# Transposes of a tile placed singly between its products instead of in runs

## The chip, the cores and the metric

One core of a Trainium2 chip runs the kernel. The time is the device time of one execution in microseconds. Three executions of the kernel before took 886.3, 887.34 and 889.62 us; the median, 887.34 us, is the time before.

## The reference

The input x has 8 x 1024 tokens of 256 values. A block in the manner of a state-space layer is added to it, and then a mixture of experts:

```python
x = x + attn(layernorm(x))      # delta = softplus(x @ W1.T + b1); Bm, Cm: 16 wide
                                # y = sum_n Cm * x * delta * Bm
logits = layernorm(x) @ router  # 8 experts, the best 2 of each token, their softmax weights
gating, up = x @ Wg[e], x @ Wu[e]          # 256 -> 512
down = (silu(gating) * up) @ Wd[e]         # 512 -> 256
x = x + sum over the 2 experts of weight * down
```

All values are float32. The kernel computes an expert's output only for tokens that were routed to it.

## The kernel before

The tokens are handled in 32 pairs of 128-token columns. For each pair the first half of the kernel is done (layer norm, the products z, softplus, residual, second norm, logits, ranking of the experts), and each token's row is scattered into a DRAM array sorted by expert. From this array 135 tiles of 128 rows are read, each belonging to one expert, and an indirect DMA with addition puts the weighted result into the output.

For precision each fp32 operand of the expert products is split into a high and a low part, and a product is the sum high*low + high*high + low*high. So gate has 2 chunks x 3 products of 512 columns, up the same, and down 4 chunks x 3 products of 256 columns.

One tile k goes through these steps. SP loads its rows into xg (L391). TensorE transposes them in two pieces into PSUM, xbank, a part of hx (transpose_x, L1292). ScalarE writes the high part (high_x, L702), VectorE the low part (low_x, L1047). TensorE does gate and up (gate_up, L1304). ScalarE writes silu(gate) into h (L707), VectorE multiplies h by up (fuse, L1054). TensorE transposes h in four pieces into hbank, another bank of hx (transpose_h, L1316). ScalarE writes the high part (high_h, L712), VectorE the low part (low_h, L1058). TensorE does down into ybank (L1323): four products of high and low weights, and then eight alternating, high with high and low with high. ScalarE scales ybank into yt (scale_y, L727), and POOL adds it to the output (L532).

There is one h, one hbank, one xbank, one gate bank and one up bank; xg, xg_t and yt have two buffers. Each engine has its order written out by hand, and semaphores count tiles. The waits that matter here are these. Silu of tile k waits for gate_done of tile k and for th_done of tile k-1, as it overwrites h (L705, L706). Gate of tile k waits for act_done of tile k-1, up for h_done of tile k-1 (L1308). Transpose_h of tile k waits for hl_done of tile k-1 and h_done of tile k. Down of tile k waits for hl_done of tile k, for y_ready of tile k-1 and for its high weights. High_h of tile k waits for th_done of tile k and for down_done of tile k-1. SP's load of tile k waits for tx_done of tile k-2 or more, its load of weights for down_done.

The loop over turns t has the phase i = t % 4; four turns share one pair step s. On TensorE a turn holds, in order: transpose_h(t-1); down(t-2); the z products where i = 0; transpose_x(t+2); ranking where i = 1, four transposes of the second norm's rows where i = 2, logits and four transposes of the first norm where i = 3; and gate_up(t+1). On ScalarE it holds high_h(t-1), scale_y(t-2), high_x(t+2), the pair's work (where i = 0 the whole softplus with its exponentials and table loads), and silu(t+1). After silu of a turn with i = 3 stands a table load (L811). On VectorE it holds fuse(t), low_h(t-1) and low_x(t+2), with the pair's small instructions between them. The pair's work on TensorE ends in steps: the z products after turn 103, all of it after turn 111.

Of the kernel before, what the change touches and what calls it, by code (L numbers as in the profile page):

```python
# [4 lines left out]
P = 128  # L5
D = 256
DC = D // P
# [8 lines left out]
FC = F // P  # L16
# [9 lines left out]
TILES = TOP_K * TOKENS // P + E - 1  # L26
# [15 lines left out]
def moe_program(nc, x_in, wz_in, bz_in, router_in, gate_up_in, down_in, out):  # L42
# [13 lines left out]
    def place(name, shape, dt):  # L56
        size = 1
        for s in shape[1:]:
            size *= s
        size *= 2 if dt == bf16 else 4  # L60
        t = nc.alloc_sbuf_tensor_at(name, shape, dt, offset=at[0])
        at[0] += -(-size // 32) * 32
        return t

    ident = place("ident", [P, P], f32)
# [5 lines left out]
    start = at[0]  # L71
# [6 lines left out]
    start = at[0]  # L78
# [5 lines left out]
    start = at[0]  # L84
    xg_t = place("xg_t", [P, 2, 2, DC, P], f32r)
# [4 lines left out]
    h = place("h", [P, F], f32)  # L90
# [13 lines left out]
    xg = place("xg", [P, 2, ROW], f32)  # L104
# [63 lines left out]
    with ctx:  # L168
        def sem(name):
            return ctx.enter_context(nc.semaphore(name))  # L170
# [6 lines left out]
        hbank, xbank, ybank = hx[:, 0], hx[:, 1, 0:D], ybank2[:, 0:D]  # L177
# [109 lines left out]
        tx_done = sem("tx_done")  # L287
        xh_done = sem("xh_done")
        xl_done = sem("xl_done")
# [3 lines left out]
        h_done = sem("h_done")  # L293
        th_done = sem("th_done")
        hh_done = sem("hh_done")
        hl_done = sem("hl_done")
# [18 lines left out]
        def need(eng, semaphore, value):  # L315
            if value > 0:
                eng.wait_ge(semaphore, value)
# [17 lines left out]
        def loaded(k):  # L335
            return load_row[k % 2], 16 * (k // 2 + 1)
# [4 lines left out]
        def stages(s):  # L341

            return s + 2 in ALL_PAIRS, s + 1 in ALL_PAIRS, s in ALL_PAIRS, s - 1 in ALL_PAIRS, s - 2 in ALL_PAIRS
# [13 lines left out]
        with nc.Block() as block:  # L357
# [868 lines left out]
            def _(eng):  # L1226
                T = nc.tensor
# [4 lines left out]
                def products(s):  # L1232

                    eng.wait_ge(xt1_done, s + 1)
                    need(eng, z_free, s - 1 if s < FROM else s)
                    for c in range(G):
                        T.matmul(z_of(s)[:, c, 0:NZ], ones_row[:], bz[:], start=True, stop=False,
                                 skip_group_check=True)
                    for c in range(G):
                        for k in range(DC):  # L1240
                            last = T.matmul(z_of(s)[:, c, 0:NZ], xt_of(s)[:, c, k], wz[:, k], start=False,  # L1241
                                            stop=k == DC - 1, skip_group_check=True)
                    last.then_inc(z_done, 1)

                def ranking(s):
                    eng.wait_ge(chose, s - 1)
                    need(eng, counted, s - 2)
                    T.matmul(rank, upper[:], chosen[:], start=True, stop=False, skip_group_check=True)
                    T.matmul(rank[:, 1], ones[:], chosen[:, 0], start=False, stop=True, skip_group_check=True)
                    for c in range(G):  # L1250
                        last = T.matmul(total, ones[:], chosen[:, c], start=c == 0, stop=c == G - 1,
                                        skip_group_check=True)
                    last.then_inc(ranks, 1)

                def second_transposes(s):
                    eng.wait_ge(xn2, G * s)
                    if s < FROM:
                        need(eng, xt2_done, s - 1)
                    else:
                        eng.wait_ge(z_free, min(s + 1, PAIRS))  # L1260
                    p = s - 1
                    for c in range(G):
                        for k in range(DC):
                            last = T.transpose(x2_bank(s)[:, c, k], rows_of(p)[:, c, k * P:(k + 1) * P], ident[:])
                    last.then_inc(t2_done, 1)
# [23 lines left out]
                    for _ in range(n):  # L1289
                        T.matmul(ybank2[:, 0:NZ], ones_row[:], bz[:], start=True, stop=True, skip_group_check=True)  # L1290

                def transpose_x(k):  # L1292
                    eng.wait_ge(*loaded(k))
                    need(eng, xl_done, k)
                    for c in range(DC):
                        last = T.transpose(xbank[:, c * P:(c + 1) * P], xg[:, k % 2, c * P:(c + 1) * P], ident[:])  # L1296
                    last.then_inc(tx_done, 1)

                def expert_of(k):
                    if k % TURNS == 0:  # L1300
                        eng.wait_ge(tabled, table_slot(k))
                    return eng.value_load(table[0:1, 0, k:k + 1], min_val=0, max_val=E - 1)

                def gate_up(k, e):  # L1304
                    hi, lo = (a[:, bass.ds(e, 1), :].rearrange("p a n -> p (a n)") for a in (gate_up_hi, gate_up_lo))
                    eng.wait_ge(xl_done, k + 1)
                    for which, bank, taken, done in ((0, gate, act_done, gate_done), (1, up, h_done, up_done)):
                        need(eng, taken, k)  # L1308
                        for c in range(DC):
                            w = slice((which * DC + c) * F, (which * DC + c + 1) * F)  # L1310
                            T.matmul(bank, xg_t[:, k % 2, 0, c], hi[:, w], start=c == 0, stop=False)  # L1311
                            T.matmul(bank, xg_t[:, k % 2, 0, c], lo[:, w], start=False, stop=False)  # L1312
                            last = T.matmul(bank, xg_t[:, k % 2, 1, c], hi[:, w], start=False, stop=c == DC - 1)  # L1313
                        last.then_inc(done, 1)

                def transpose_h(k):  # L1316
                    need(eng, hl_done, k)
                    eng.wait_ge(h_done, k + 1)
                    for c in range(FC):
                        last = T.transpose(hbank[:, c * P:(c + 1) * P], h[:, c * P:(c + 1) * P], ident[:])  # L1320
                    last.then_inc(th_done, 1)

                def down(k, e):  # L1323
                    lo = down_lo[:, bass.ds(e, 1), :].rearrange("p a n -> p (a n)")
                    hi = dhi[:, k % 2]
                    eng.wait_ge(hl_done, k + 1)
                    need(eng, y_ready, k)
                    for c in range(FC):
                        w = slice(c * D, (c + 1) * D)
                        T.matmul(ybank, ht[:, 0, c], lo[:, w], start=c == 0, stop=False, skip_group_check=True)  # L1330
                    eng.wait_ge(dhi_in[k % 2], 16 * (k // 2 + 1))
                    for c in range(FC):
                        w = slice(c * D, (c + 1) * D)
                        T.matmul(ybank, ht[:, 0, c], hi[:, w], start=False, stop=False, skip_group_check=True)  # L1334
                        last = T.matmul(ybank, ht[:, 1, c], hi[:, w], start=False, stop=c == FC - 1,  # L1335
                                        skip_group_check=True)
                    last.then_inc(down_done, 1)
# [15 lines left out]

                experts = {}
                eng.wait_ge(z_free, FROM)
                transpose_x(0)
                transpose_x(1)
                experts[0] = expert_of(0)
                eng.wait_ge(gu_lo, PIECES * (E - len(on_vector)))
                eng.wait_ge(gu_lo_vector, 2 * len(on_vector))  # L1360
# [6 lines left out]
                for t in range(TILES + 2):  # L1367
                    s, i = FROM + t // TURNS, t % TURNS
                    measures, enters, first, second, third = stages(s)
                    if t + 1 < TILES:  # L1370
                        experts[t + 1] = expert_of(t + 1)
                    if 1 <= t <= TILES:
                        transpose_h(t - 1)
                    if t >= 2:
                        down(t - 2, experts[t - 2])
                    if i == 0 and first:
                        products(s)
                    if t + 2 < TILES:
                        transpose_x(t + 2)
                    if i == 1 and third:  # L1380
                        ranking(s)
                    if i == 2 and second:
                        second_transposes(s)
                    if i == 3:
                        if second:
                            logit(s)
                        if enters:
                            first_transposes(s)
                    if t + 1 < TILES:
                        gate_up(t + 1, experts[t + 1])  # L1390
# [32 lines left out]
```

## Time and profile before

| | |
|---|---|
| median of three executions | 887.34 us |
| profiled execution | 886.0 us |
| its span, first to last instruction | 884.2 us |
| TensorE products, busy | 822.8 us, 93% |
| TensorE weight loads, busy | 725.0 us, 82% |
| VectorE busy | 535.7 us, 61% |
| ScalarE busy | 521.2 us, 59% |
| POOL busy | 416.7 us, 47% |
| chain that ended last: TensorE | 80% |
| mean granted clock of TensorE | 0.967 |

The first 100 us fill the pipeline and split the weights; from then on the tiles run one behind the other. A product's record begins when it is started and ends when its results are out, so the records of products that follow each other overlap, and the distance between two starts is what one costs. The bracket behind an instruction tells how long its engine had been idle and what ended that.

### The profile page before, as it was taken

Reading aid. Unit: us, or ns where it says so; the run is one execution under the profiler, and the core shown is the slowest. Engines: PE = TensorE matmul, PEld = TensorE weight load, DVE = VectorE, ACT = ScalarE, POOL = GpSimd, SP = SyncE. Lnnn points to the kernel's source line nnn. Section 1 sums busy time; section 2 is a strip of 40 time slices with the busy share of each in tenths; the row PEclk is TensorE's granted clock in tenths of the full one; section 3 lists DMA queues with packets and bytes.
Section 4 is the critical chain, followed back from the end, with each engine's and each line's share of the span. In section 5 each row is a group of like instructions: output and inputs, shape, how many; then the busy total and the mean of one; then the engine's idle time right before and its main releaser. Section 6 shows DMA issues by size and latency. Waiting matters only on the chain.

```text
span 884.2 us, 20628 instructions
## 1 busy us (share of the span) xinstructions
PE 822.8 (93%) x5122; PEld 725.0 (82%) x5122; DVE 535.7 (61%) x2115; ACT 521.2 (59%) x1078; POOL 416.7 (47%) x497
## 2 busy tenths in 40 slices
PE   6384799999999999999999999999999999899993
PEld 5374588888888888888888888888888888788882
DVE  4899766666666666666666666666665655443330
ACT  6585566666666666666666666666666654333331
POOL 3668245444544454445544544454444455433332
PEclk9767899999999999999999999999999999999997
DMA  8853467676666777677676777767676677776763
GB/s 324 338 208 128 139 158 190 182 179 183 177 172 176 183 187 185 181 171 184 186 187 175 188 186 176 185 162 187 178 182 175 168 182 175 210 168 161 179 149 68
DMA packets 78082, 160.71 MB, mean 182 GB/s; under 512 B 10259, under 2 KB 45077, under 8 KB 76821
## 3 DMA queue, kind: packets, MB, share of 16 engines
q1 hardware_dynamic: 52388, 124.33, 45.5%
q0 software_dynamic: 25584, 35.08, 22.3%
q8 instruction: 50, 0.82, 0.4%
q14 instruction: 60, 0.48, 0.2%
HBM read 111.46 MB, written 49.00 MB: 181 GB/s over the span
## 4 chain that ended last, share of the span: by engine, by line
PE 80%; DVE 7%; DMA 5%; ACT 3%; issue 2%; POOL 1%; SPq 1%; ACTq 0%; POOLq 0%; DVEq 0%
PE gate L1311 7%; PE ybank L1335 7%; PE ybank L1334 7%; PE ybank L1330 7%; PE gate L1313 6%; PE gate L1312 6%; PE up L1313 6%; PE up L1311 6%; PE up L1312 6%; PE hx L1320 6%; PE z L1241 6%; DMA out<-yt,idw 4%; PE hx L1296 3%; PE routing L1272 2%; PE z L1284 1%
## 5 line engine op out<-in xcount | busy, mean ns | idle before, releaser
L532 POOL DMA_INDIRECT out<-yt,idw x135 | 213.1, 1578 | 382.8 <-ACT yt L727 226.0
L1054 DVE TENSOR_TENSOR h<-h,up 128x512 f32<-128x512 f32 x135 | 92.8, 688 | 214.0 <-ACT h L707 212.2
L707 ACT ACTIVATE h<-gate 128x512 f32<-128x512 f32 x135 | 80.8, 599 | 205.0 <-PE hx L1320 202.5
L547 POOL DMA_INDIRECT sorted_rows<-rows,pos x120 | 118.3, 986 | 41.2 <-issue 41.2
L1335 PE MATMUL ybank<-dhi,ht 128*128 128x256 f32 x540 | 134.5, 282 | 0.0
L1334 PE MATMUL ybank<-dhi,ht 128*128 128x256 f32 x540 | 134.2, 281 | 0.0
L1058 DVE TENSOR_TENSOR ht<-hx,ht 128x512 fp32r<-128x512 f32 x135 | 92.9, 688 | 57.4 <-ACT ht L712 55.6
L712 ACT ACTIVATE ht<-hx 128x512 fp32r<-128x512 f32 x135 | 80.7, 598 | 70.0 <-PE ybank L1335 67.8
L1311 PE MATMUL gate<-gate_up_hi,xg_t 128*128 x270 | 118.2, 438 | 2.8 <-ACT h L707 1.8
L1313 PE MATMUL gate<-gate_up_hi,xg_t 128*128 x270 | 106.6, 395 | 0.0
L1312 PE MATMUL gate<-gate_up_lo,xg_t 128*128 x270 | 106.3, 394 | 0.0
L1313 PE MATMUL up<-gate_up_hi,xg_t 128*128 x270 | 106.0, 393 | 0.0
L1311 PE MATMUL up<-gate_up_hi,xg_t 128*128 x270 | 106.0, 392 | 0.0
L1312 PE MATMUL up<-gate_up_lo,xg_t 128*128 x270 | 105.1, 389 | 0.0
L1334 PEld LDWEIGHTS ybank<-dhi,ht 128*128 128x128 f32 x540 | 101.9, 189 | 0.0
L1335 PEld LDWEIGHTS ybank<-dhi,ht 128*128 128x128 f32 x540 | 101.9, 189 | 0.0
L1330 PE MATMUL ybank<-down_lo,ht 128*128 x540 | 97.1, 301 | 1.6 <-DVE ht L1058 1.6
L1320 PEld LDWEIGHTS hx<-ident,h 128*128 128x128 f32 x540 | 66.8, 140 | 19.3 <-DVE ht L1058 1.7
L1320 PE MATMUL hx<-ident,h 128*128 128x128 f32 x540 | 80.8, 272 | 1.5 <-DVE ht L1058 1.5
L524 POOL COPY idw<-xg 128x9 int32<-128x9 int32 x135 | 70.4, 522 | 10.0 <-DMA xg<-sorted_rows 8.1
L1330 PEld LDWEIGHTS ybank<-down_lo,ht 128*128 128x128 f32 x540 | 72.8, 190 | 1.8 <-issue 1.8
L702 ACT ACTIVATE xg_t<-hx 128x256 fp32r<-128x256 f32 x135 | 52.1, 386 | 25.6 <-PE hx L1296 24.7
(185 smaller groups left out, 1620.5 us busy)
## 6 DMA issues: line engine op xcount, KB each, us to landing
dhi<-down_high SPq DMA_DIRECT2D x135, 512.0 KB, 4.0
xg<-sorted_rows SPq DMA_DIRECT2D x135, 132.5 KB
gate_up_raw<-gate_up_in SPq DMA_DIRECT2D x8, 1024.0 KB, 9.8
x<-x_in SPq DMA_DIRECT2D x27, 256.0 KB, 3.9
out<-x SPq DMA_DIRECT2D x27, 256.0 KB, 4.7
down_raw<-down_in SPq DMA_DIRECT2D x8, 512.0 KB, 9.5
down_high<-dhi SPq DMA_DIRECT2D x8, 512.0 KB, 3.4
out<-yt,idw POOLq DMA_INDIRECT x135, 4.0
```

What stands on the lines that cost most here:

```text
L532: eng.indirect_dma_start(out, bass.IndirectOffsetOnAxis(idw[:, k % 8, 0:1].bitcast(u32), 0), yt[:, k % 2], None, compute_op=ALU.add).then_ ...
L547: eng.indirect_dma_start(sorted_rows, bass.IndirectOffsetOnAxis(pos[:, p % 2, k, c:c + 1], 0), rows_of(p)[:, c, :], None).then_inc(scatter ...
L707: A.activation(h[:], gate, ACT.Silu).then_inc(act_done, 1)
L1054: V.tensor_tensor(h[:], h[:], up, ALU.mult).then_inc(h_done, 1)
L1058: V.tensor_tensor(ht[:, 1].rearrange("p c n -> p (c n)"), hbank, ht[:, 0].rearrange("p c n -> p (c n)").bitcast(f32), ALU.subtract).then_i ...
L1311: T.matmul(bank, xg_t[:, k % 2, 0, c], hi[:, w], start=c == 0, stop=False)
L1312: T.matmul(bank, xg_t[:, k % 2, 0, c], lo[:, w], start=False, stop=False)
L1313: last = T.matmul(bank, xg_t[:, k % 2, 1, c], hi[:, w], start=False, stop=c == DC - 1)
L1320: last = T.transpose(hbank[:, c * P:(c + 1) * P], h[:, c * P:(c + 1) * P], ident[:])
L1330: T.matmul(ybank, ht[:, 0, c], lo[:, w], start=c == 0, stop=False, skip_group_check=True)
L1334: T.matmul(ybank, ht[:, 0, c], hi[:, w], start=False, stop=False, skip_group_check=True)
L1335: last = T.matmul(ybank, ht[:, 1, c], hi[:, w], start=False, stop=c == FC - 1, skip_group_check=True)
```

## The change

The x transposes of tile k+1 are issued inside gate of tile k, each piece behind the first product of a chunk. The h transposes of tile k+1 are issued inside down of tile k, each piece between the two products of a chunk in its second loop. What each transpose waits for, which bank it writes and how often the counters rise stays the same. The first two tiles' x transposes and the first tile's h transposes still stand by themselves.

```diff
-                def transpose_x(k):
-                    eng.wait_ge(*loaded(k))
-                    need(eng, xl_done, k)
-                    for c in range(DC):
-                        last = T.transpose(xbank[:, c * P:(c + 1) * P], xg[:, k % 2, c * P:(c + 1) * P], ident[:])
-                    last.then_inc(tx_done, 1)
+                def transpose_x(k, c):
+                    if c == 0:
+                        eng.wait_ge(*loaded(k))
+                        need(eng, xl_done, k)
+                    last = T.transpose(xbank[:, c * P:(c + 1) * P], xg[:, k % 2, c * P:(c + 1) * P], ident[:])
+                    if c == DC - 1:
+                        last.then_inc(tx_done, 1)
...
-                            T.matmul(bank, xg_t[:, k % 2, 0, c], hi[:, w], start=c == 0, stop=False)
-                            T.matmul(bank, xg_t[:, k % 2, 0, c], lo[:, w], start=False, stop=False)
-                            last = T.matmul(bank, xg_t[:, k % 2, 1, c], hi[:, w], start=False, stop=c == DC - 1)
+                            T.matmul(bank, xg_t[:, k % 2, 0, c], hi[:, w], start=c == 0, stop=False,
+                                     skip_group_check=True)
+                            if which == 0 and 1 <= k and k + 1 < TILES:
+                                transpose_x(k + 1, c)
+                            T.matmul(bank, xg_t[:, k % 2, 0, c], lo[:, w], start=False, stop=False,
+                                     skip_group_check=True)
+                            last = T.matmul(bank, xg_t[:, k % 2, 1, c], hi[:, w], start=False, stop=c == DC - 1,
+                                            skip_group_check=True)
...
-                def transpose_h(k):
-                    need(eng, hl_done, k)
-                    eng.wait_ge(h_done, k + 1)
-                    for c in range(FC):
-                        last = T.transpose(hbank[:, c * P:(c + 1) * P], h[:, c * P:(c + 1) * P], ident[:])
-                    last.then_inc(th_done, 1)
+                def transpose_h(k, c):
+                    if c == 0:
+                        need(eng, hl_done, k)
+                        eng.wait_ge(h_done, k + 1)
+                    last = T.transpose(hbank[:, c * P:(c + 1) * P], h[:, c * P:(c + 1) * P], ident[:])
+                    if c == FC - 1:
+                        last.then_inc(th_done, 1)
...
                         T.matmul(ybank, ht[:, 0, c], hi[:, w], start=False, stop=False, skip_group_check=True)
+                        if k + 1 < TILES:
+                            transpose_h(k + 1, c)
...
-                    if 1 <= t <= TILES:
-                        transpose_h(t - 1)
+                    if t == 1:
+                        for c in range(FC):
+                            transpose_h(0, c)
...
-                    if t + 2 < TILES:
-                        transpose_x(t + 2)
```

## Rows read from the trace of the kernel before

**Rows 1.** The page: busy time and share of TensorE; its granted clock in 40 slices.
```profile
PE 822.8 (93%) x5122; PEld 725.0 (82%) x5122; DVE 535.7 (61%) x2115; ACT 521.2 (59%) x1078; POOL 416.7 (47%) x497
...
PEclk9767899999999999999999999999999999999997
```

**Rows 2.** Waits of TensorE, 300 to 800 us: total, times, longest.
```profile
PE hx L1296 <- DMA xg<-sorted_rows: 3.1, 2, 2.3
PE gate L1311 <- ACT h L707: 0.9, 1, 0.9
```

**Rows 3.** Timeline of TensorE, turns i = 0 and i = 1: start, duration, instruction.
```profile
405.42 0.60 PE L1320 MATMUL hx<-ident,h 128*128 128x128 f32 x4
...
407.28 0.43 PE L1237 MATMUL z<-bz,ones_row 128*128 128x288 f32 x2
...
409.93 0.40 PE L1312 MATMUL gate<-gate_up_lo,xg_t 128*128 x1
410.17 0.40 PE L1313 MATMUL gate<-gate_up_hi,xg_t 128*128 x1
...
414.35 0.38 PE L1296 MATMUL hx<-ident,xg 128*128 128x128 f32 x2
414.57 0.17 PE L1248 MATMUL routing<-chosen,upper 128*128 128x16 bf16 x1
...
415.12 0.39 PE L1312 MATMUL gate<-gate_up_lo,xg_t 128*128 x1
```

**Rows 4.** Timeline of TensorE, turn i = 2.
```profile
419.50 0.38 PE L1296 MATMUL hx<-ident,xg 128*128 128x128 f32 x2
...
420.39 0.40 PE L1312 MATMUL gate<-gate_up_lo,xg_t 128*128 x1
```

**Rows 5.** Timeline of TensorE, turn i = 3.
```profile
401.18 0.38 PE L1296 MATMUL hx<-ident,xg 128*128 128x128 f32 x2
...
402.91 0.40 PE L1312 MATMUL gate<-gate_up_lo,xg_t 128*128 x1
```

**Rows 6.** Timeline of all engines, a turn near the end.
```profile
768.28 0.38 PE L1296 MATMUL hx<-ident,xg 128*128 128x128 f32 x2
...
768.54 0.60 ACT L712 ACTIVATE ht<-hx 128x512 fp32r<-128x512 f32 x1 [0.83 <-PE ybank L1335]
...
768.73 0.40 PE L1312 MATMUL gate<-gate_up_lo,xg_t 128*128 x1
```

**Rows 7.** Timeline of ScalarE in the stretch of rows 3.
```profile
406.11 0.60 ACT L707 ACTIVATE h<-gate 128x512 f32<-128x512 f32 x1 [2.64 <-PE hx L1320]
407.24 1.28 ACT L811 ACT_TABLE_LOAD   x1 [0.53 <-issue]
408.53 0.60 ACT L712 ACTIVATE ht<-hx 128x512 fp32r<-128x512 f32 x1
...
409.90 0.38 ACT L702 ACTIVATE xg_t<-hx 128x256 fp32r<-128x256 f32 x1 [0.40 <-PE hx L1296]
...
413.94 0.60 ACT L707 ACTIVATE h<-gate 128x512 f32<-128x512 f32 x1
```

**Rows 8.** Timeline of TensorE's weight loads, turn i = 1.
```profile
414.35 0.14 PEld L1296 LDWEIGHTS hx<-ident,xg 128*128 128x128 f32 x1
414.46 0.10 PEld L1248 LDWEIGHTS routing<-chosen,upper 128*128 128x128 bf16 x1
414.57 0.10 PEld L1249 LDWEIGHTS routing<-chosen,ones 128*128 128x128 bf16 x1
```

**Rows 9.** Stretches: length; busy of PE, PEld, DVE, ACT, POOL; clock; DMA share, GB/s.
```profile
65.00:71.00 6.00, 3.55 (x25) 2.81 (x24) 5.76 (x16) 5.76 (x14) 5.67 (x6) 0.97 0.60 224
96.00:98.50 2.50, 2.36 (x6) 1.88 (x7) 2.33 (x16) 1.00 (x1) 0.55 (x3) 0.50 0.17 54
110.00:400.00 290.00, 289.94 (x1846) 256.30 (x1845) 185.75 (x797) 187.30 (x391) 136.09 (x158) 1.00 0.70 179
```

**Rows 10.** Timeline of TensorE, first tile's gate products.
```profile
97.16 0.63 PE L1313 MATMUL gate<-gate_up_hi,xg_t 128*128 x1
97.58 0.63 PE L1311 MATMUL gate<-gate_up_hi,xg_t 128*128 x1
```

More of the change, by code:

```diff
@@ L1355, in _ @@
                 eng.wait_ge(z_free, FROM)
-                transpose_x(0)
-                transpose_x(1)
+                for k in range(2):
+                    for c in range(DC):
+                        transpose_x(k, c)
                 experts[0] = expert_of(0)
```

## The prediction

> **What bounds the kernel now.** I read the page's totals and clock line first, then TensorE's waits, then the timeline of four neighbouring turns on TensorE and on ScalarE. TensorE is busy 93% of the span, and its granted clock is at the full level (2.4 GHz) from the sixth slice to the last but one [rows 1]. Between 300 and 800 us it waits three times only, 4.0 us together [rows 2]. So in the steady part every microsecond of TensorE is a microsecond of the kernel, and any wait put in front of TensorE is paid in full unless other TensorE work of the same turn stands in front of it. A turn is one expert tile; four turns (i = 0, 1, 2, 3) also carry one pair of token columns, and the extra work of the pair is different in each.
>
> I call D the moment at which the last down product of a turn gives way to the next instruction, and G the moment at which gate and up's twelve products really begin. The first product after another kind of work is recorded early, so I take G as the start of the second product less one product spacing, 0.23 us (409.93 to 410.17) [rows 3]. From D to G there are today:
> - i = 0: 407.28 to 409.70, 2.42 us, of which 0.22 are the two x transposes, the rest z products [rows 3].
> - i = 1: 414.35 to 414.89, 0.54 us: x transposes and four small routing products [rows 3], and a short wait (below).
> - i = 2: 419.50 to 420.16, 0.66 us: six transposes, two of x and four of the pair's rows, at 0.11 [rows 4].
> - i = 3: 401.18 to 402.68, 1.50 us: x transposes, logit products, four transposes [rows 5].
> - in the turns from 110 on nothing but the x transposes: 768.28 to 768.50, 0.22 us [rows 6].
>
> **What the change does to the order of waits.** There is one buffer h. Silu of tile t writes it (L707) and waits until h of tile t-1 has been transposed (th_done). Today the four h transposes open the turn (405.42), the twelve down products follow, and D is 407.28: 1.86 us, of which the transposes have 0.44 and each down product 0.12. ScalarE does silu under the down products, from 406.11 [rows 3, 7]. Silu (0.60 us) is over at 406.71, before D, and gate's wait for it (L1308, act_done) costs nothing. ScalarE's idle time in front of silu ends with L1320 [rows 7]: it is already waiting for nothing but the transposes. After the change the fourth h transpose stands in front of the very last down product. Its start is at D less one down product (0.12 us) less itself (0.11), so D - 0.23. A record of two transposes lasts 0.38 us and one of four 0.60, so they start 0.11 apart, the last at 405.75, and silu starts 0.36 after that [rows 3, 7]. New silu start: D + 0.14; end D + 0.74. From the end of silu to G it takes 0.35 us where TensorE really waits for it: silu 413.94 + 0.60 = 414.54, G = 414.89 [rows 3, 7]. New earliest G is then D + 1.09 us. The wait that was hidden behind down is now paid wherever the turn has less than 1.09 us of other TensorE work between down and gate.
>
> At the same time the x transposes, which stood there as cover, go into the gate products. They cost the same 0.22 us there, and they end later: the second one starts after four products and one transpose, G + 4 x 0.23 + 0.11 = G + 1.03. ScalarE's high_x (L702), which stands in its queue ahead of the pair's work and of the next silu, moves with it.
>
> **The price of a transpose itself.** In a run they start 0.11 us apart, and the pair of x takes 414.35 to 414.57, again 0.11 each [rows 3]. The question is whether one standing alone is cheaper, as its weight load and the next could hide under long products. The row that speaks is the pair's second transpose: it is followed by a bf16 load that is recorded with 0.10 us against 0.14 for the transpose's own, and the next bf16 load stands 0.11 us later, not sooner: the first routing product, too, starts only 0.11 us after the transpose [rows 3, 8]. A transpose behind a down product already starts at that product's spacing, so there is nothing at its front to gain either. I take 0.11 for each of the six in every turn, wherever they stand: no gain, no loss. Bounds: half of it, 0.055, if only its columns counted (6 x 134 x 0.055 = 44 us less), and 0.02 more for each if every change between fp32 and the rounded type costs something (16 us more); the spacings in front of and behind transposes show no such cost beyond 0.01.
>
> **The sum, turn by turn.** Extra time of a turn = (new G - D) + 0.22 for the x transposes now inside - (old G - D).
> - i = 3: other work is 1.50 - 0.22 = 1.28, over 1.09. Extra 0.
> - i = 0: 2.20, over 1.09. Extra 0. But ScalarE is later: silu ends at D + 0.74 instead of before D, then comes the same 0.53 us of issue and a 1.28 us table load (407.24), and high_h starts at D + 2.56 instead of 408.53 (D + 1.25). High_h and scale_y take it to about D + 3.5. High_x needs the x transposes: G + 1.03 + 0.35 = D + 3.6. From high_x to the next silu ScalarE works without a gap, 409.90 to 413.94, 4.04 us [rows 7]. So silu starts at D + 7.64. DVE's low_h still ends (about D + 3.9) well before the next down at D + 5.18 (the next D, below, less 1.86).
> - i = 1: the next D comes 2.20 + 12 x 0.23 + 0.22 + 1.86 = 7.04 us after the last (today 7.07, 407.28 to 414.35 [rows 3]), so silu starts at this D + 0.60, not at D + 0.14. G = D + 0.6 + 0.60 + 0.35 = D + 1.55. Extra 1.55 + 0.22 - 0.54 = 1.23. If the chain on ScalarE were hidden it would be 1.09 + 0.22 - 0.54 = 0.77.
> - i = 2: 1.09 + 0.22 - 0.66 = 0.65.
> - plain turns: 1.09 + 0.22 - 0.22 = 1.09. Such a turn has 0.22 + 2.76 + 1.86 = 4.84 us today and will have 5.93.
>
> Counts: pairs run fully for turns 1 to 103. 26 turns of i = 1 at 1.23 make 32.0; 26 of i = 2 at 0.65 make 16.9. Turns 104 to 109 have parts of the pair work: two i = 0 without z products at 1.09, two i = 1 taken at 1.0, one i = 2 at 0.65, one i = 3 at 0.2: 5.0. Turns 110 to 133, 24 at 1.09: 26.2. Off goes 1.1, as one of the two waits of the x transposes for their DMA (3.1 us in two places, the longest 2.3) is partly absorbed by a longer turn [rows 2]. The last tiles have no gate behind them; scale_y stands behind silu and comes 0.5 later (my estimate, from silu's end at D + 0.74 against high_h's start 0.26 after D today, 768.54 [rows 6]). Sum: 32.0 + 16.9 + 5.0 + 26.2 - 1.1 + 0.5 = 79.5 us.
>
> The profiled execution took 886.0 us (span 884.2), the median of three runs is 887.34, 1.3 more. 886.0 + 79.5 = 965.5; on the median's footing 966.8. I predict **966 us**.
>
> What else is moved and costs nothing: SP's load of a tile waits for the x transposes of the tile before (tx_done), so issue and use move together by the same 1 us, and turns get longer, not shorter. The load of dhi waits for down_done, two turns ahead of its use. POOL's adds wait for y, and gain slack from longer turns. high_h waits for down_done as before, and then for silu in front of it on ScalarE; its tile is needed a whole gate block later (2.8 us of products).
>
> **Rivals.**
> 1. The forecast, hidden wait becomes paid wait: 0.83. Its own range is 950 to 978 (i = 1 at 0.77 is 12 us less; i = 3 not quite covered, 0.2 x 26, and 0.01 for each transpose are 13 us more).
> 2. The wait comes as forecast, but a lone transpose costs half: 886.0 + 79.5 - 44 = 922 and, if only the gate ones gain, 951. For it: a 0.23 us product has room to hide a load. Against: the 0.11 in front of the bf16 product. Chance 0.07.
> 3. The clock falls. TensorE is idle up to 1.2 us in a turn that was seamless. At the half level (1.2 GHz) products follow about every 0.42 us instead of 0.23, in a stretch whose clock is 0.50 [rows 9, 10]; a plain turn would take about 3.5 us more, and one turn in ten at that level gives 13 x 3.5 = 47 us: 1013. For it: the level did fall in the early part. Against: between 65 and 71 us TensorE was busy 3.55 of 6 us and the mean clock was 0.97 [rows 9], while the plain turn after the change would be busy 5.1 of 5.93. Chance 0.06. By the Trainium skill, same page, Part 4, transposes do not count as busy in the way of products; then today's runs of six (0.66 us, i = 2) would be a danger that the change takes away; the clock held at 1.00 over them [rows 9].
> 4. Not slower: transposes become nearly free. It decides at 79.5 / (6 x 134) = 0.099 us saved of the 0.11 for each. Only if both load and columns vanish under the neighbours would the time be 886 or less (at zero cost 877). One array executes them in order, so I give it 0.02.
> 5. The change does not do what it says, for example the wait of silu is met earlier because th_done counts an earlier tile: the counts in L706 and L1321 say otherwise. Time 886. Chance 0.02.
>
> **Numbers.** Within 0.5% (4.4 us, about what a measurement of this kernel can tell from no change) 0.03 (rival 5 and half of 4), faster 0.01, slower 0.96. The range leaves out the clock case and part of rival 2: 940 to 982.
>
> **What would show it.** TensorE's waits should list gate L1311 <- ACT h L707 with 60 to 70 us in some 75 turns, from nearly none: about 0.8 recorded in plain turns, 0.4 in i = 2, 1.1 to 1.2 in i = 1, none in i = 0 and 3. Plain turns should last 5.93 instead of 4.84; transposes should keep 0.11 behind and in front. A clock line with digits under 9 in the middle would be rival 3; plain turns of 5.6 us rival 2; down products still ending after silu would refute the whole step.

## The result, and the profile after

The changed kernel takes 966.14 us (median of 4 executions, 964.78 to 967.12) against 887.46 us for the one before (4 executions, 886.3 to 889.62). The ratio is 1.0882, 95% interval 1.0857 to 1.0908: slower by 79 us. The prediction was 966 us. The profiled executions are 80.8 us apart in span (965.0 against 884.2), 2 more than the medians: that of before, at 886.0 us, was 1.5 under its median, and that of the change, at 966.76, 0.6 above it.

The page of the profile of the kernel before has this chain by engine:

```profile
PE 80%; DVE 7%; DMA 5%; ACT 3%; issue 2%; POOL 1%; SPq 1%; ACTq 0%; POOLq 0%; DVEq 0%
```

The page of the kernel after: totals, clock, and the chain by engine.

```profile
PE 845.5 (88%) x5122; PEld 730.1 (76%) x5122; DVE 544.8 (56%) x2115; ACT 527.2 (55%) x1078; POOL 416.3 (43%) x497
...
PEclk9675899999999999999999999999999999999998
...
PE 69%; ACT 15%; DVE 7%; issue 5%; ACTq 1%; DMA 1%; POOL 0%; SPq 0%; DVEq 0%; POOLq 0%
```

The number of instructions is that of [rows 1] on every engine, and the clock line has its nines from the sixth slice on as before. What changed is who ends the waits: ScalarE now has 15% of the chain that ended last, where it had 3%, and TensorE 69% instead of 80%.

The waits of TensorE in the kernel after (total in us, times, longest):

```profile
PE gate L1312 <- ACT h L707: 64.5, 81, 2.6
...
PE ybank L1337 <- DVE ht L1058: 3.6, 2, 2.1
...
PE hx L1296 <- DVE xg_t L1047: 1.2, 1, 1.2
```

In the kernel before, gate's wait for silu over the whole trace was

```profile
PE gate L1311 <- ACT h L707: 1.8, 2, 0.9
```

and it is now 64.5 us in 81 turns. The waits of the x transposes for their DMA (3.1 us in [rows 2]) are not in the list any more.

TensorE in the kernel after, first turn i = 1 and then a plain turn (start, duration, instruction):

```profile
415.49 0.27 PE L1326 MATMUL hx<-ident,h 128*128 128x128 f32 x1
415.52 0.36 PE L1344 MATMUL ybank<-dhi,ht 128*128 128x256 f32 x1
415.73 0.18 PE L1248 MATMUL routing<-chosen,upper 128*128 128x16 bf16 x1
...
417.09 0.50 PE L1312 MATMUL gate<-gate_up_hi,xg_t 128*128 x1 [1.11 <-ACT h L707]
417.43 0.27 PE L1296 MATMUL hx<-ident,xg 128*128 128x128 f32 x1
...
801.81 0.28 PE L1341 MATMUL ybank<-dhi,ht 128*128 128x256 f32 x1
801.93 0.27 PE L1326 MATMUL hx<-ident,h 128*128 128x128 f32 x1
801.96 0.36 PE L1344 MATMUL ybank<-dhi,ht 128*128 128x256 f32 x1
803.15 0.50 PE L1312 MATMUL gate<-gate_up_hi,xg_t 128*128 x1 [0.82 <-ACT h L707]
803.48 0.27 PE L1296 MATMUL hx<-ident,xg 128*128 128x128 f32 x1
803.51 0.48 PE L1316 MATMUL gate<-gate_up_lo,xg_t 128*128 x1
803.83 0.40 PE L1318 MATMUL gate<-gate_up_hi,xg_t 128*128 x1
```

ScalarE in the kernel after, in the same two turns and the turn i = 0 ahead of the first:

```profile
408.80 0.60 ACT L707 ACTIVATE h<-gate 128x512 f32<-128x512 f32 x1 [2.81 <-PE hx L1326]
409.45 1.28 ACT L811 ACT_TABLE_LOAD   x1
410.75 0.60 ACT L712 ACTIVATE ht<-hx 128x512 fp32r<-128x512 f32 x1
...
412.21 0.39 ACT L702 ACTIVATE xg_t<-hx 128x256 fp32r<-128x256 f32 x1 [0.49 <-PE hx L1296]
...
414.95 1.28 ACT L796 ACT_TABLE_LOAD   x1
416.24 0.60 ACT L707 ACTIVATE h<-gate 128x512 f32<-128x512 f32 x1
...
802.30 0.60 ACT L707 ACTIVATE h<-gate 128x512 f32<-128x512 f32 x1 [3.27 <-PE hx L1326]
802.94 0.60 ACT L712 ACTIVATE ht<-hx 128x512 fp32r<-128x512 f32 x1
```

In the plain turn (one without pair work) the last h transpose starts at 801.93, silu at 802.30 (0.37 later), and it ends at 802.90. The second instruction in gate, the x transpose, starts at 803.48, so the first product really began at 803.48 - 0.23 = 803.25, 0.35 after silu. Against [rows 6], where gate began 0.22 us after D, the last down product ends its turn at about 802.16 here, and gate begins 1.09 us later. From tile to tile such a turn lasts 5.95 us (median) where it lasted 4.84; forecast were 5.93. In the turn i = 1 (D is 415.73) silu starts at 416.24: it did not wait for a transpose (nothing stands in brackets) but for the chain of softplus work in front of it on ScalarE, which began with high_x at 412.21, as in [rows 7] 4.03 us before silu. High_x itself had waited for an x transpose inside gate.

To see where the 80.8 us lie I took, for each tile, the start of its first up product in both traces, and compared the distances from tile to tile. "Extra" is the growth of such a distance, a mean over all turns of its kind between turns 4 and 103, and for plain turns the value of nearly all from 114 on. The forecasts are those of the prediction, counted for the same turns.

| turns | extra forecast | measured | times | sum measured |
|---|---|---|---|---|
| i = 0 | 0 | 0.01 | 25 | 0.3 |
| i = 1 | 1.23 | 1.18 | 25 | 29.4 |
| i = 2 | 0.65 | 0.70 | 25 | 17.5 |
| i = 3 | 0 | 0.05 | 25 | 1.3 |
| turns 0 to 3 | 1.9 | 3.7 | | 3.7 |
| turns 104 to 109 | 5.0 | 3.6 | | 3.6 |
| turns 110 to 133 | 1.09 each, less 1.1 | 1.09 to 1.11 each, less a DMA wait | 24 | 24.2 |
| end | 0.5 | 0.8 | | 0.8 |

### The profile page after: what moved, and what is told of

It is laid out like the page before. It is cut to its first block, busy times and chain, and to the rows that moved or that the text cites. A ratio compares the mean times of both kernels' runs of the same rounds, so it can differ in the third digit from the quotient of the medians.

```text
span 965.0 us, 20628 instructions
## 1 busy us (share of the span) xinstructions
PE 845.5 (88%) x5122; PEld 730.1 (76%) x5122; DVE 544.8 (56%) x2115; ACT 527.2 (55%) x1078; POOL 416.3 (43%) x497
## 4 chain that ended last, share of the span: by engine, by line
PE 69%; ACT 15%; DVE 7%; issue 5%; ACTq 1%; DMA 1%; POOL 0%; SPq 0%; DVEq 0%; POOLq 0%
PE gate L1312 9%; PE gate L1318 6%; PE gate L1316 6%; PE z L1241 5%; PE ybank L1341 5%; PE ybank L1337 5%; PE up L1312 5%; PE up L1316 5%; PE up L1318 5%; PE hx L1326 5%; ACT h L707 5%; PE ybank L1344 5%; PE hx L1296 3%; ACT L796 3%; PE routing L1272 2%
## 5 line engine op out<-in xcount | busy, mean ns | idle before, releaser
L1344 PE MATMUL ybank<-dhi,ht 128*128 128x256 f32 x540 | 190.3, 364 | 0.0
L1312 PE MATMUL gate<-gate_up_hi,xg_t 128*128 x270 | 123.6, 458 | 65.5 <-ACT h L707 64.5
L1341 PE MATMUL ybank<-dhi,ht 128*128 128x256 f32 x540 | 152.4, 282 | 0.0
L1326 PE MATMUL hx<-ident,h 128*128 128x128 f32 x540 | 146.3, 272 | 0.0
L1316 PE MATMUL gate<-gate_up_lo,xg_t 128*128 x270 | 129.3, 479 | 0.0
L1312 PEld LDWEIGHTS gate<-gate_up_hi,xg_t 128*128 128x128 f32 x270 | 50.9, 189 | 87.1 <-issue 79.7
L1318 PE MATMUL gate<-gate_up_hi,xg_t 128*128 x270 | 107.5, 398 | 0.0
L1337 PEld LDWEIGHTS ybank<-down_lo,ht 128*128 128x128 f32 x540 | 82.6, 189 | 15.0 <-issue 4.0
L1337 PE MATMUL ybank<-down_lo,ht 128*128 x540 | 86.0, 281 | 3.6 <-DVE ht L1058 3.6
L1047 DVE TENSOR_TENSOR xg_t<-hx,xg_t 128x256 fp32r<-128x256 f32 x135 | 56.7, 420 | 37.7 <-ACT xg_t L702 37.2
```

## The experiments

All times are compared with runs of the kernel before on the same chip (887.3 to 887.4 us). In each kernel "down" keeps its twelve products and every counter its meaning.

| kernel | h transposes | x transposes | us | ratio, 95% interval |
|---|---|---|---|---|
| h_single | singly, last loop of down | as before | 933.16 | 1.0516, 1.0483 to 1.0549 |
| h_run | run of four, one product behind it | as before | 934.58 | 1.0531, 1.0498 to 1.0565 |
| h_mid | run of four, four products behind it | as before | 905.08 | 1.0192, 1.017 to 1.0215 |
| h_first | singly, first loop of down | as before | 888.97 | 1.0019, 1.0003 to 1.0036 |
| x_only | as before | in gate | 922.51 | 1.0392, 1.0358 to 1.0426 |
| x_but0 | as before | in gate except i = 0 | 898.94 | 1.0128, 1.0096 to 1.016 |
| x_but01 | as before | in gate except i = 0, 1 | 892.04 | 1.0045, 1.0025 to 1.0065 |
| both_first | singly, first loop of down | in gate | 928.23 | 1.0447, 1.0422 to 1.0471 |
| x_ahead_of_z | as before | a run, ahead of z in i = 0 | 882.01 | 0.9939, 0.9917 to 0.9962 |
| h_first_xz | singly, first loop of down | a run, ahead of z in i = 0 | 885.29 | 0.9974, 0.9958 to 0.9991 |

**h_single: the h part alone.** The changed kernel with transpose_x back behind the z products:

```diff
-                            if which == 0 and 1 <= k and k + 1 < TILES:
-                                transpose_x(k + 1, c)
...
+                    if t + 2 < TILES:
+                        transpose_x(t + 2)
```

> The h transposes alone are moved (singly between the last eight down products); the x transposes stand between down and gate as before. Theory (silu's wait for th_done is no longer hidden, gate starts at the earliest 1.09 us after D): plain turns and i = 2 keep the 0.22 us of x transposes as cover, so extra is 0.87 in 24 plain turns, 0.43 in 26 turns i = 2, about 0.9 in 26 turns i = 1 (ScalarE's table load and high_h are late), 0 in i = 0 and 3; with 4 for turns 104 to 109 and the start some 60 us: 946 us, ratio 1.067. Rival (transposes standing singly are what costs, the sum 79 us spread over six transposes a turn): 4/6 of it, 53 us, with no waits of gate for silu: 940 us. Rival (x does all of it): 887 us.

Measured 933.16 us. The waits of gate for silu appear, 32.3 us in 54 turns, so neither rival's picture holds (no waits, or 887 us), and the theory's terms for plain turns (0.85 to 0.87 against 0.87) and for i = 2 (0.44 against 0.43) came out. The sum missed by 13 us, and 9 to 10 of them lie in one term: the extra of turns i = 1 is 0.53, not 0.9. The trace shows why. ScalarE, h_single, turns i = 0 and 1:

```profile
420.26 0.60 ACT L707 ACTIVATE h<-gate 128x512 f32<-128x512 f32 x1 [3.78 <-PE hx L1323]
420.87 1.28 ACT L811 ACT_TABLE_LOAD   x1
422.17 0.60 ACT L712 ACTIVATE ht<-hx 128x512 fp32r<-128x512 f32 x1
...
423.02 0.39 ACT L702 ACTIVATE xg_t<-hx 128x256 fp32r<-128x256 f32 x1
...
425.77 1.28 ACT L796 ACT_TABLE_LOAD   x1
427.28 0.60 ACT L707 ACTIVATE h<-gate 128x512 f32<-128x512 f32 x1 [0.23 <-PE hx L1323]
```

In [rows 7] the table load came 0.53 us after silu had ended ("issue"). Here, and in the changed kernel (408.80 + 0.60 to 409.45), it follows at once. I had carried the 0.53 along as a constant. Without it the chain is over at 427.05, before the transposes release silu, and the i = 1 turns pay the ordinary wait alone: D is 427.14, silu starts at 427.28.

The 0.53 us was a property of some turns, of which I had read one, and not of every turn. Between the two instructions ScalarE's queue reads the next tile's expert number (L719). Line 719 in the kernel before (duration in ns: least, median, most):

```profile
L719 ACTq TENSOR_LOAD <-table x135: 273/333/1085, 111.6 to 869.1; - x135
```

and line 811 of the same kernel, what its engine had idled for in front of it:

```profile
L811 ACT ACT_TABLE_LOAD  x27: 1283/1283/1283, 123.7 to 735.1; - x27
...
issue: 5.4, 12
```

The read took 0.85 us in that turn against a median of 0.33. In each of the 27 turns with a table load the idle time in front of it is the duration of that read less 0.33 us, and 0.02 us where the read was shorter. It is 0.5 us or more in 6 of the 27, and the median is 0.11; the row above counts only the 12 that are over 0.15.

**h_run: the same place, not singly.**

```diff
                         T.matmul(ybank, ht[:, 0, c], hi[:, w], start=False, stop=False, skip_group_check=True)
-                        if k + 1 < TILES:
-                            transpose_h(k + 1, c)
+                        if k + 1 < TILES and c == FC - 1:
+                            for i in range(FC):
+                                transpose_h(k + 1, i)
```

> As h_single, but the four h transposes stand in one run ahead of the last down product, so that their end is at the same moment and only the singleness is gone. Theory (place alone matters): the same time as h_single within 2 us, 946 us. Rival (a lone transpose is cheaper by half): h_single is faster than this by 3 x 134 x 0.055 = 22 us. Rival (a lone transpose costs a change of mode, 0.02 or more each way): this is faster than h_single by 8 us or more.

Measured 934.58 against 933.16 us, and every kind of turn agrees within 0.04 us. A lone transpose is neither cheaper by half (22 us) nor dearer by 8: to the accuracy of these runs only the place of the last one matters.

**h_mid: the dose.** As h_run, with the run ahead of the third pair of the loop (c == 2).

> As h_run (four h transposes in one run inside down, x as before), but with four down products behind the run instead of one: th_done comes 3 x 0.12 = 0.35 us earlier against D. Theory (what is paid is silu's wait, less cover): each plain turn costs 0.87 - 0.35 = 0.52 more than before, i = 2 0.44 - 0.35 = 0.09, i = 1 0.2 to 0.3 (0.53 less 0.35, or a little more where ScalarE's chain is the later one): 12.5 + 2.3 + 6 + some 3 at start and end, 910 us, ratio 1.026. Rival (any break inside down's second loop costs the same, wherever it is): 934 us as in h_run.

Measured 905.08 us; extras 0.48 to 0.51 in plain turns, 0.09 in i = 2, 0.20 in i = 1. Against h_run, giving silu 0.35 us more took 0.34 to 0.37 us off each of the three. The waits of gate for silu fell with it. TensorE's waits, h_run:

```profile
PE gate L1311 <- ACT h L707: 32.7, 54, 1.4
```

and h_mid:

```profile
PE gate L1311 <- ACT h L707: 11.2, 30, 1.4
```

The total came out 5 us under the 910 expected; the start of the program, for which the sum had some 3 us together with the end, lost nothing here.

**h_first: singly, but early.**

```diff
                     for c in range(FC):
                         w = slice(c * D, (c + 1) * D)
                         T.matmul(ybank, ht[:, 0, c], lo[:, w], start=c == 0, stop=False, skip_group_check=True)
+                        if k + 1 < TILES:
+                            transpose_h(k + 1, c)
```

> The h transposes stand singly, one behind each of the four products of down's first loop; x as before. They end 1.07 - 0.11 us before D instead of 0.12, silu starts at D - 0.70 and is over at D - 0.10, gate can start at D + 0.25. Theory: with 0.22 of x transposes as cover only 0.03 in a plain turn is left: 887 to 889 us, ratio 1.00. Rival (singleness costs): some 53 us more, 940. Rival (a lone transpose is cheaper by half): 29 us less, 858.

Measured 888.97 us, ratio 1.0019 (1.0003 to 1.0036): four of the six transposes stand alone, and of the 46 us of h_single 1.6 are left. In this kernel's trace gate waits for silu in three turns only:

```profile
PE gate L1311 <- ACT h L707: 3.2, 3, 1.3
```

Both rivals on the singleness are out, in either direction.

**x_only: the x part alone.** The changed kernel with transpose_h back at the head of the turn.

> The x transposes alone are moved into gate; the h transposes open the turn as before. Theory: no wait for th_done appears, but high_x comes about 1 us later in i = 0 and with it the softplus chain on ScalarE and the silu behind it, so that 26 turns i = 1 and the two like them near the end cost 1.2 each and all other turns nothing: 34 us, 921 us, ratio 1.038, and all waits of gate for silu in turns i = 1. With the h part it overlaps in the turns i = 1: the two parts measured alone add up to more than both together. Rival (x transposes only give up cover for the h part's wait, and cost nothing alone): 887 us. Rival (each transpose alone costs): 2/6 of 79, 26 us, spread over all turns: 913 us.

Measured 922.51 us. The extra is 1.18 in i = 1, 0.04 in i = 2 and 3, 0.01 in i = 0 and 0.01 to 0.03 in the plain turns: in the steady part nearly all in one kind of turn, as the theory had it. The first four turns cost another 3.2 us. ScalarE, x_only, turn i = 0:

```profile
402.32 0.47 ACT L727 ACTIVATE yt<-ybank,idw 128x256 f32<-128x256 f32 x1
404.58 0.38 ACT L702 ACTIVATE xg_t<-hx 128x256 fp32r<-128x256 f32 x1 [1.79 <-PE hx L1296]
...
408.61 0.60 ACT L707 ACTIVATE h<-gate 128x512 f32<-128x512 f32 x1
```

High_x stands 1.79 us idle in front of the whole chain, and silu follows 4.03 us behind it, 0.52 after D (408.09) where it had been 0.41 ahead of D.

One thing in the expectation is only half confirmed. The parts alone give 45.7 and 35.1 us, 80.8 together, and the change 78.7: nearly the plain sum. By kind of turn it is not additive at all. In i = 1 the two give 0.53 and 1.18 and both together 1.18, the later of two waits; in plain turns they give 0.86 and 0.02 and together 1.10, since with x inside gate the h part's wait has lost its 0.22 us of cover. The two effects happen nearly to cancel: 26 x 0.53 = 14 us less, and 0.22 in each of 50 turns, 11 us, more.

**x_but0 and x_but01: where x may move.**

```diff
-                            if which == 0 and 1 <= k and k + 1 < TILES:
+                            if which == 0 and 1 <= k and k + 1 < TILES and (k == 1 or (k - 1) % TURNS != 0):
...
+                    if i == 0 and 0 < t and t + 2 < TILES:
+                        for c in range(DC):
+                            transpose_x(t + 2, c)
```

(x_but01: `> 1` and `i < 2` in their place.)

> As x_only, but in turns i = 0 the x transposes stay behind the z products, where they were. Theory (all of x_only's 35 us arises in turns i = 1, since in i = 0 high_x stands ahead of the softplus chain on ScalarE): the extra of turns i = 1 falls from 1.18 to 0, all other turns stay at 0.01 to 0.05: 889 to 892 us. Rival (moving x costs by itself in the turns i = 1, as the wait there loses its cover of 0.22 us): extra of turns i = 1 stays at 0.2 or more, 895 us and up.

Measured 898.94 us. The extra of i = 1 fell from 1.18 to 0.24, not to 0. So the chain behind the late high_x is most of it, and the rival is right on the rest.

> As x_but0, but the x transposes keep their old place in turns i = 1 too, and stand in gate only in turns i = 2, i = 3 and the plain ones. x_but0 left an extra of 0.24 us in the turns i = 1. Theory (those turns had a hidden wait for silu of about 0.12 us even before, so work taken from in front of gate is added in full behind it): that extra goes to 0 to 0.02, the sum falls by 25 x 0.22 = 5.5 us and 2 at the start, to 890 or 891 us. Rival (the 0.24 is the late tx_done of the turn, whose effect on ScalarE reaches into the next turn): the extra appears in the turns i = 3 or stays, 896 us or more.

Measured 892.04 us; the extra of i = 1 is 0.00, those of the plain turns and of i = 2 and 3 are 0.00 to 0.04. So turns i = 1 were waiting for silu already in the kernel before, and 0.22 us moved from in front of that wait to behind it is paid in full. The total is 1 us over the 890 to 891 expected. About 2.6 us of the 4.7 that remain arise in the first three turns, where the expected gain of 2 us did not come.

**both_first.** The x transposes in gate, the h transposes as in h_first.

> All six transposes stand singly: x in gate as in the change, h behind the four products of down's first loop. Theory: th_done 1.07 us ahead of D takes the paid wait out of plain turns but for 0.2 us (gate at the earliest D + 0.25 and no x as cover), i = 2 is covered, i = 1 keeps the 1.18 of ScalarE's chain: 35 + 24 x 0.24 = 41 us, 928 us, against 966 of the change. Rival (the change's cost is in the number of lone transposes): 966 us.

Measured 928.23 us, extras 0.25 to 0.30 in plain turns, 0.05 in i = 2, 1.17 in i = 1. All six transposes stand singly as in the change, and it is 38 us faster: the cost is not in their number or their singleness.

**x_ahead_of_z: a version faster than both.** The kernel before with this alone:

```diff
-                    if i == 0 and first:
-                        products(s)
                     if t + 2 < TILES:
                         transpose_x(t + 2)
+                    if i == 0 and first:
+                        products(s)
```

> The kernel before with one thing exchanged: in turns i = 0 the x transposes stand ahead of the z products, not behind them. high_x starts about 0.4 us earlier (when scale_y is done), so does the softplus chain, and silu is over 0.2 us before D in turns i = 1. Theory: the wait hidden in those turns, 0.54 - 0.42 = 0.12 us, goes: 26 x 0.12 = 3 us faster, 884 us, ratio 0.9965. Rival (softplus waits for z, which now comes 0.22 us later only in order but not in need, or the chain is held by VectorE): no difference, 887 us.

Measured 882.01 us (8 executions, 879.73 to 885.94), ratio 0.9939 (0.9917 to 0.9962). The extra of turns i = 1 is -0.17, all others are within 0.02 of zero. ScalarE, x_ahead_of_z, turn i = 0:

```profile
382.87 0.47 ACT L727 ACTIVATE yt<-ybank,idw 128x256 f32<-128x256 f32 x1
383.23 0.39 ACT L702 ACTIVATE xg_t<-hx 128x256 fp32r<-128x256 f32 x1
...
386.16 1.28 ACT L796 ACT_TABLE_LOAD   x1
387.45 0.60 ACT L707 ACTIVATE h<-gate 128x512 f32<-128x512 f32 x1
388.78 0.60 ACT L712 ACTIVATE ht<-hx 128x512 fp32r<-128x512 f32 x1 [0.73 <-PE ybank L1335]
```

High_x follows scale_y without the 0.40 us of idle time that [rows 7] show, and after silu ScalarE is now idle for 0.73 us until down is done: silu has slack where it was late. Line 702, what high_x idled for, in the kernel before:

```profile
PE hx L1296: 24.7, 28
```

and in x_ahead_of_z:

```profile
PE hx L1296: 7.1, 5
```

Of the 24.7 us, 8.4 lie in the first three tiles and one near the end. The rest is 0.7 us on average in front of the chains of the turns i = 0, more than the 0.40 of the turn in [rows 7], since most other turns have a shorter read ahead of the table load. In x_ahead_of_z none of these chains has such a wait. The turns i = 1 give 26 x 0.166 = 4.3 us; part of it is lost again in the profiled run near the end, where two more x transposes wait for their rows than the two of [rows 2]. TensorE's waits, x_ahead_of_z, 690 to 790 us:

```profile
PE hx L1296 <- DMA xg<-sorted_rows: 5.2, 4, 2.1
```

I had expected 3 us, from a turn's wait of 0.12; it was worth 0.05 more. The medians are 5.3 us apart and the profiled spans 2.8, so what the change is worth beyond the 4.3 us of these turns stays open.

**h_first_xz.** h_first and x_ahead_of_z together.

> Both harmless moves together: h transposes singly in down's first loop, x transposes ahead of the z products in turns i = 0. Theory: h standing singly there costs what h_first showed (1.5 us), the exchange brings what x_ahead_of_z showed (5 us): 883 to 884 us, ratio 0.996. Rival (both act on the same wait of the turns i = 1 and spoil each other, as silu there now waits for th_done, D - 0.70): the gain of the turns i = 1 shrinks from 0.166 to under 0.05 each, 887 us.

Measured 885.29 us, ratio 0.9974 (0.9958 to 0.9991), between theory and rival: the extra of i = 1 is -0.11 instead of -0.17. ScalarE, h_first_xz, silu of a turn i = 1:

```profile
389.08 0.60 ACT L707 ACTIVATE h<-gate 128x512 f32<-128x512 f32 x1 [0.24 <-PE hx L1323]
```

It waits for the h transposes again, as the rival has it, but that wait ends early enough to leave most of the gain. h_first's own 0.01 to 0.02 in each turn is another part. The rest, some 1 us, stays open.

## Why the prediction came out

The prediction said that silu's wait for th_done, hidden under twelve down products, would come out from under them, and that the x transposes would carry the softplus chain with them. The runs show both. The total agrees better than its parts, though: the profiled spans differ by 80.8 us against a sum of 79.5, and misses of +1.8, +1.5 and +0.3 us stand against -1.4 and -0.9. That they cancel so far was luck. Point by point:

- **Earliest gate at D + 1.09 us**, from 0.23, 0.36, 0.60 and 0.35. In the plain turn above it is 1.09, and the plain turns grew by 1.09 to 1.11. Four experiments that shift only this moment (h_single, h_run, h_mid, h_first) follow it within 0.04 us in turns i = 2 and in the plain ones.
- **A lone transpose costs 0.11 us as in a run.** 801.93 less 801.81 is the 0.12 of a down product in front of it, and 803.83 less 803.48 is 0.35 for an x transpose and a gate product of 0.23 together; h_run against h_single and h_first show that nothing is won or lost beyond 1 to 2 us. Rival 2 (922 or 951 us) fell with that. By the Trainium skill, TensorE: Matmul & The Clock Gate, section LDWEIGHTS, a load takes its columns divided by 1.2 GHz, an estimated 107 ns for 128 columns; the measured 0.11 agrees with it. Of the section Back-to-back issue gap neither the 56 ns of a product without the time of a load nor the some 81 ns that it gives for a stream of loads and products of 128 columns appeared. That the load is what sets the 0.11 us was not tried by itself.
- **i = 1 at 1.23, i = 2 at 0.65**: 1.18 and 0.70. The first was right in its mechanism and its size, though one of its steps missed: the 0.53 us of issue in front of the table load, taken from a single turn where the median is 0.11. In the change it does not show, because high_x waits for the x transposes in any case ([0.49 <-PE hx L1296] above is that slack). With x left in place it shows, and the expectation of h_single was 13 us off, most of it by this. The extra 0.05 us in i = 2 and in i = 3 goes with x in gate (0.04 in x_only); what causes it was not tried.
- **Start and end.** Turns 0 to 3 cost 3.7 us, not 1.9: turns 1 and 2 grew by 1.7 us each, and the sum had the 1.23 and 0.65 of the steady pattern for them. What ends last there was not followed up. Turns 104 to 109 cost 3.6, not 5.0, and the DMA waits of the x transposes were absorbed more than by the 1.1 taken off. These misses, +1.8, -1.4 and -0.9, with 1.5 more from the steady turns and 0.3 from the end, make the 80.8 out of 79.5 us.
- **The range of the forecast.** Its lower end, 950, does not follow from the 12 us in its brackets, which give 954.
- **The clock** stayed at its full level (nines from the sixth slice to the last but one) with gaps of 0.4 to 1.1 us in nearly all of the 81 turns that waited, so rival 3 did not come. Rivals 4 and 5 are excluded by the time, by h_run and by the waits.
- **The recorded waits** were forecast as 60 to 70 us in some 75 turns and are 64.5 us in 81, with 0.82 in plain turns, 0.39 in i = 2 and 1.11 in i = 1, forecast 0.8, 0.4 and 1.1 to 1.2.

## What to carry to other kernels

When an instruction is moved on the engine that bounds, ask first whose wait it releases, not what it costs: a transpose that freed a single buffer cost 0.11 us anywhere, but standing 1.3 us later against the end of down it uncovered silu, 46 us in all. Count the work between the release and the next use as cover, kind of turn by kind of turn, and look at the in-order queue of the released engine: one instruction near its head that comes late (high_x) makes everything behind it late. The same reading turned round gave the faster version: move forward what heads the longest chain on the other engine.

## What I had not expected of the hardware

ScalarE's read of one table entry into a register (L719) took from 0.27 to 1.09 us in one execution of the kernel before, with the same instruction, and in the turn of [rows 7] it held up a table load by 0.53 us. Up to 0.33 us of it lay hidden under silu, and every further part was idle time in front of the table load. In the change its median was 0.28 us, and in h_single the profile lists issue time in front of 2 of the 27 table loads, 0.5 us together. What makes the read long was not tried. A stretch marked "issue" in one turn is to be compared with the other turns before it goes into a sum.
